# A fused transformer kernel's last attention: two sets of scores issued earlier, the first batch's softmax sums and divisions issued later

## The edit

On TensorE, `attn1_scores(b, 2)` stands ahead of `attn1_queries(b + 1)` and not behind it (turns 1 and 2; in turn 3 there are no queries), and `attn1_scores(b + 1, 0)` stands ahead of `heads(b - 1)` of the turn before (turns 2 and 3). On VectorE, the four sums of turn 0 stand behind the four tails and not one behind each. On GpSimd the four divisions of turn 0 stand behind the moments of the last tails, at the start of the attention's own loop. ScalarE's order is as it was.

```diff
@@ ffn_gpsimd
                     attn1_keys(pool, 1)
-                    for j in range(TT):
-                        attn1_divide(pool, 0, j)
                 after(pool, f_var, i, TT, TT)
@@ ffn_vector
                     moments(order, j, [x_tile])
                     add_eps(j).then_inc(f_var, 1)
-                    if i == LAST:
-                        attn1_invert_sum(dve, s_order, 0, j)
                 order.end()
+            for j in range(TT):
+                attn1_invert_sum(dve, s_order, 0, j)
@@ attn1_gpsimd
             for b in range(B):
                 if 1 <= b < LAST:
                     attn1_keys(pool, b + 1)
+                if b == 0:
+                    for j in range(TT):
+                        attn1_divide(pool, 0, j)
                 add_bias(b)
                 values(b)
@@ attn1_tensor
                 if b == 0:
                     pe.wait_ge(c_sub, TT)
-                else:
+                elif b == 1:
                     attn1_scores(pe, b, 0)
-                    if b == 1:
-                        fold()
+                    fold()
+                if b:
                     attn1_scores(pe, b, 1)
                 gate_part(pe, b)
                 if b < LAST:
@@
                     project(b - 2, 0)
                     project(b - 2, 1)
+                if b:
+                    attn1_scores(pe, b, 2)
                 if b < LAST:
                     attn1_queries(pe, b + 1)
                 if b:
-                    attn1_scores(pe, b, 2)
                     probabilities(b - 1, 0, 2)
                     attn1_scores(pe, b, 3)
                     probabilities(b - 1, 2, 2)
@@
                 if b >= 1:
                     probabilities(b - 1, 6, 2)
+                    if b < LAST:
+                        attn1_scores(pe, b + 1, 0)
                     heads(b - 1)
```

## The computation

```python
def _L1_xattn_ref(q, k, v, mask, ...):          # q: (4, 512, 256); k, v: (4, 64, 256)
    qh, kh, vh = (proj(q, Wq, bq), proj(k, Wk, bk), proj(v, Wv, bv))    # 16 heads of 16
    scores = jnp.einsum('bhqd,bhkd->bhqk', qh, kh) / jnp.sqrt(jnp.float32(D_K))
    scores = jnp.where(mask == 0, jnp.float32(-1000000000.0), scores)
    attn = jax.nn.softmax(scores, axis=-1)
    x = jnp.einsum('bhqk,bhkd->bhqd', attn, vh)
    ...
x = x + _L0_ffn_ref(_layernorm(x, axis=-1), ...)
x = x + _L1_xattn_ref(_layernorm(x, axis=-1), ctx_1024, ctx_1024, mask_1x1xSxS2_ik1, ...)
x = x + _L1_ffn_ref(_layernorm(x, axis=-1), ...)                        # the experts
```

## The kernel as it stood

| what | value |
|---|---|
| time, median of 3 | 794.04 us |
| the profiled execution: its own time / its span | 790.77 us / 789.0 us |
| busy: TensorE, VectorE, ScalarE, GpSimd | 739.6, 451.9, 265.9, 183.5 us |
| mean granted TensorE clock | 0.99 |
| chain that ended last, by engine | PE 80%, DVE 11%, issue 3%, ACT 2% |
| the 4 tails with the sums of turn 0 on VectorE | 520.38 to 537.73 us |
| one set of scores on TensorE (L1361 and L1365 in the chain) | 1.06 + 0.22 us |
| one batch's queries on TensorE (L1416 in the chain) | 3.43 us |
| one tile's sum and reciprocal on VectorE (L1385, L1386) | 1.14 + 0.25 us |
| one tile's maximum and subtraction in the chain (L1376, L1377) | 1.14 + 1.22 us |
| TensorE begins turns 2 and 3 (first set of scores) | 554.81, 576.10 us |
| last heads of turn 3's loop on TensorE | 593.01 us |

### Profiler output for the unedited kernel

How to read it: one execution, slowest core, us unless ns; L and a number is a source line. 1 busy time by engine, 2 the same in 40 slices (tenths; PEclk the granted TensorE clock), 3 DMA queues, 4 the chain that set the end, 5 groups by cost and what they waited for, 6 DMA issues and landing times.

```text
span 789.0 us, 11308 instructions
## 1 busy us (share of the span) xinstructions
PE 739.6 (94%) x4168; PEld 574.1 (73%) x4168; DVE 451.9 (57%) x867; ACT 265.9 (34%) x488; POOL 183.5 (23%) x183
## 2 busy tenths in 40 slices
PE   5999999999999999999999999998977699999995
PEld 3666576678888888888889887775655597777664
DVE  4565479888972663356425642779798742333331
ACT  3434133143511251125212522166566332223221
POOL 3022235551020011001200120028664222222221
PEclk9999999999999999999999999999999899999999
DMA  8980800003200000000000000000923879799850
GB/s 317 385 270 15 358 1 1 0 1 127 89 1 2 2 3 2 2 2 2 2 2 2 2 2 15 1 2 1 401 80 108 289 255 312 258 288 303 299 184 8
DMA packets 21726, 86.64 MB, mean 110 GB/s; under 512 B 3229, under 2 KB 12384, under 8 KB 16352
## 3 DMA queue, kind: packets, MB, share of 16 engines
q1 hardware_dynamic: 19088, 78.18, 28.3%
q0 software_dynamic: 2560, 7.34, 2.7%
HBM read 79.22 MB, written 18.35 MB: 124 GB/s over the span
## 4 chain that ended last, share of the span: by engine, by line
PE 80%; DVE 11%; issue 3%; ACT 2%; DMA 1%; POOL 1%; SPq 0%; DVEq 0%; POOLq 0%
PE ps L1196 40%; PE ps L2266 8%; PE ps L2232 5%; PE ps L596 5%; PE ps L547 4%; PE ps L2224 3%; PE ps L533 2%; DVE head_sum L1385 2%; PE ps L625 1%; DVE head_max L1376 1%; DMA xs<-rows,token_in 1%; PE ps L1361 1%; PE ps L541 1%; PE ps L1416 1%; PE ps L649 1%
## 5 line engine op out<-in xcount | busy, mean ns | idle before, releaser
L1282 ACT ACTIVATE f_raw<-ps,cols 128x512 f32<-128x512 f32 x96 | 66.2, 690 | 224.5 <-PE ps L1196 209.3
L1196 PE MATMUL ps<-f_hb_hi,fh 128*128 128x512 f32 x256 | 100.5, 393 | 0.0
L1196 PE MATMUL ps<-f_ha_hi,fh 128*128 128x512 f32 x256 | 99.8, 390 | 0.0
L1196 PE MATMUL ps<-f_hb_lo,fh 128*128 128x512 f32 x256 | 99.7, 389 | 0.0
L1196 PE MATMUL ps<-f_ha_lo,fh 128*128 128x512 f32 x256 | 99.6, 389 | 0.0
L2266 PE MATMUL ps<-ew,hT 128*128 (+1 forms) x304 | 69.2, 380 | 2.2 <-ACT hT L2319 1.8
L2266 PEld LDWEIGHTS ps<-ew,hT 128*128 128x128 f32 (+1 forms) x304 | 50.3, 170 | 15.0 <-issue 4.1
L1316 DVE CAST f_ha_hi<-f_raw 128x512 fp32r<-128x512 f32 x32 | 14.0, 438 | 79.0 <-ACT f_raw L1282 79.0
L1196 PEld LDWEIGHTS ps<-f_hb_hi,fh 128*128 128x128 f32 x256 | 48.1, 188 | 11.8 <-issue 1.9
L1196 PEld LDWEIGHTS ps<-f_hb_lo,fh 128*128 128x128 f32 x256 | 48.0, 188 | 10.1 <-issue 0.2
L1196 PEld LDWEIGHTS ps<-f_ha_hi,fh 128*128 128x128 f32 x256 | 48.1, 188 | 9.9
(11 more groups left out here) (342 smaller groups left out, 1418.1 us busy)
## 6 DMA issues: line engine op xcount, KB each, us to landing
ew<-in_ew SPq DMA_DIRECT2D x27, 1028.0 KB, 6.8
fh<-fh_copy SPq DMA_DIRECT2D x2, 4096.0 KB, 14.8
ew<-in_ew SPq DMA_DIRECT2D x1, 8192.0 KB, 23.7
b_rows<-in_eb SPq DMA_DIRECT2D x14, 256.0 KB
fw<-fw_copy SPq DMA_DIRECT2D x3, 1024.0 KB, 6.8
x_res<-in_x SPq DMA_DIRECT2D x4, 512.0 KB, 10.6
rows<-x_res SPq DMA_DIRECT2D x4, 512.0 KB, 3.4
rows<-xn_e SPq DMA_DIRECT2D x4, 512.0 KB, 3.0
```

Of the source, the lines that this page charges most:

```text
L1196: ins = nc.tensor.matmul(out, *((xk, wk) if swap else (wk, xk)), start=(k == 0 and part == 0), stop=(k == w.shape[1] - 1 and part == 1))
L1282: nc.scalar.activation(f_raw[:, m % 3, :], ps[:, ring_bank(n), :], ACT.Silu if m < KH else ACT.Gelu, scale=col(("w1_s", "h1_s", "h2_s")[m ...
```

## On the chip

Run time went down by 0.7%.

The changed kernel took 787.64 us (median of 13 executions, 786.08 to 793.81) where the kernel before took 793.69 us (13 executions, 790.67 to 799.08): ratio 0.993, 95% interval 0.9905 to 0.9955, or 5.6 us (3.6 to 7.5) of 793.7. The profiled execution took 787.64 us with a span of 785.9 us, 3.1 us less than the 789.0 us of the profiled execution before.

The account below looks back on a forecast made before the run. TensorE was taken to bound the whole span, but VectorE and ScalarE the chain in this stage. Turn 3's first maximum 2.8 us earlier gave 794.04 - 2.8, about 791.2 us, range 788.8 to 793.3.

Parts of the forecast that it names:

- The tails, about 4 us: Feed-forward tails: all four residual additions take 0.42 us, so VectorE reaches turn 1's first maximum about 4 us before 537.64 us.
- Turn 2's first scores fill TensorE's gap, and turn 2 begins some 4 us early: Turn 2's start: scores fill TensorE's 1.35 us idle, ending VectorE's 2.82 us wait; first maximum some 4 us before 556.20 us.
- The third scores of turn 2, a small gain against later queries: Turn 2: the 2.51 us idle before 565.40 us goes, queries come 1.28 us later, fourth maximum starts 3.2 us earlier.
- Turn 3's first maximum 2.8 us earlier, handed on to the end: Turn 3's first maximum, at 577.62 us, moves up 2.8 us, handed on to routing, gathering and the experts.
- The sum "794.04 - 2.8, about 791.2 us": Whole kernel: the 2.8 us at turn 3's first maximum, taken off 794.04 us, gives about 791.2 us.
- The way to a slower time: Attention turns: queries delay ScalarE's copies by 1.28 us, ScalarE's order sets turn ends; about 796.6 us, chance of slower 0.05.

Follow-up runs that it names:

- the tails alone: Only the sums and divisions of turn 0 moved behind the tails, TensorE in its old order, against the kernel before: 793.0 us against 792.96 us, ratio 0.9992.

## Looking back

### Why the prediction was right in its mechanism and too small in its size

**The main cause.** The kernel became faster because the softmax divisions of turn 0 on GpSimd no longer run beside the residual additions of the last feed-forward tails on VectorE, and because TensorE's new order lets two thirds of the time so won reach the end of the attention's loop. Three additions took 1.95 us each beside a division and take 0.42 us now. Three times 1.53 is 4.59 us, and turn 1's first maximum came 4.56 us earlier, counted from the first tail's addition. The second and third slow additions of the kernel before, each beside its division:

```profile
528.45 1.90 POOL L1522 TENSOR_TENSOR c_first<-c_first,head_sum 128x1024 f32<-128x1024 f32 x1 [2.78 <-DVE head_sum L1386]
...
528.68 1.95 DVE L1336 TENSOR_TENSOR x_res<-x_res,f_tmp 128x256 f32<-128x256 f32 x1
...
533.13 1.90 POOL L1522 TENSOR_TENSOR c_first<-c_first,head_sum 128x1024 f32<-128x1024 f32 x1 [2.78 <-DVE head_sum L1386]
...
533.36 1.95 DVE L1336 TENSOR_TENSOR x_res<-x_res,f_tmp 128x256 f32<-128x256 f32 x1
```

Of the 4.56 us TensorE's new order keeps two thirds: the last heads of the attention's loop come 3.02 us earlier, in two traces of the changed kernel alike. With its old order some 1.2 us are kept, an estimate from a trace at a lower clock (57.17 us to turn 3's first maximum, less 1.58 us for the clock, against 56.78 us before). Neither part alone shows a gain: with the sums and divisions moved alone the kernel took 793.0 us and with TensorE's order changed alone 791.9 us, against 792.96 us before on the same chip, and both intervals include no gain (they allow at most 2.7 and 2.9 us). With both, the ratio was 0.993.

The Trainium skill, "SBUF — State Buffer", section "Who interferes with whom", says: "A DVE instruction with two SBUF inputs contends with a GpSimd instruction that reads SBUF". The trace agrees: the addition with both inputs in SBUF took 1.95 us and ended about when the division did (524.00 + 1.95 = 525.95 against 523.76 + 1.91 = 525.67), while the sums, with one input, took 1.16 us beside the divisions.

**The tails, about 4 us: right.** 4.56 us from tail to maximum, 4.87 us by position; 0.3 of that is only that the tails began 0.31 us earlier in that execution.

**Turn 2's first scores fill TensorE's gap, and turn 2 begins some 4 us early: right.** It began 4.37 us earlier. With these scores put back behind the heads, the 2.82 us wait came back and turn 3 began 1.50 us later.

**The third scores of turn 2, a small gain against later queries: right.** The forecast had the fourth maximum of turn 2 3.2 us earlier, net of the delay; it came 3.34 us earlier. The wait of 2.51 us moved, rather than went, to 2.55 us ahead of the fourth scores. Still, with the third scores put back behind the queries turn 3 began 0.76 us later.

**Turn 3's first maximum 2.8 us earlier, handed on to the end: nearly right.** It came 3.02 us earlier in the stage and 3.33 us by position. The experts' first products started 3.36 us earlier, and the span ended 3.1 us earlier.

**The sum "794.04 - 2.8, about 791.2 us": the step that failed.** The term of 2.8 us, which the stage shows as 3.0, stood for the whole change of the time, and was taken off the median of three executions. Measured were 6.05 us between the medians and 3.6 to 7.5 us by the ratio; 787.64 us lies 1.2 us below the range. The stage's 3.0 us lie below that interval. A second comparison, with both kernels on one chip, gave 3.56 us between the medians and 4.7 us by the ratio (2.4 to 7.0). There the fastest executions differ by 3.29 us and those with a mean granted clock of 0.988 or more by 3.74 us. So the change is worth 3 to 4 us in like executions of that chip; in the first comparison the fastest differ by 4.59 us. The rest may lie in how many executions have such a clock: 15 of 25 of the changed kernel and 19 of 52 of the kernel before where it was recorded, but these are in part from different chips, and on the one chip they shared it was 6 of 12 against 8 of 23. Whether the change causes this, or chance does, stays open. For the change speaks that the changed kernel kept a clock of 1.00 in turn 1 when its tails came late, at 525.16 us, where three kernels with only a part of the change, their tails also after 524.8 us, fell to 0.69 to 0.91; but that is one execution, and the only trace of the kernel before has early tails.

**The way to a slower time, in which later queries delay ScalarE's copies and these set each turn's end: the delay is there, the loss is not.** ScalarE's second copy of the queries came 0.51 us later in turn 1 and 1.19 us later in turn 2 than with the third scores behind the queries, and yet turn 3 began 0.76 us sooner. The 1.35 us lost in turn 2 came with the early first scores. From its first maximum to turn 3's, turn 2 took 22.8 to 23.1 us in every kernel that had the first scores ahead of the heads, wherever its third scores stood, and 21.4 us in every kernel that had not. The early first scores let VectorE begin turn 2 2.91 us sooner (30.99 against 33.90 us). TensorE reached the heads no sooner (30.65 against 30.66 us) and its second scores, behind them, only 1.19 us sooner (32.51 against 33.70 us), and turn 3 began only 1.50 us sooner. For in the changed kernel the chain that ended last runs through TensorE and ScalarE up to VectorE's sum at 570.38 us (start, us, what):

```profile
559.08 3.65 PE ps L1414 x8
...
562.75 0.70 ACT c_qT L1426
...
569.40 0.95 ACT c_tok L1760
...
570.38 1.23 DVE head_sum L1383
```

In the kernel before it had gone over to VectorE at 565.40 us, at turn 2's third maximum. VectorE's waits for ScalarE's exponentials rose from 0.2 to 1.9 us, and were 0.9 us with the third scores put back.

### What to carry to other kernels

Look for VectorE instructions with two SBUF inputs whose duration differs from one copy to the next; here four equal additions took 0.42, 1.95, 1.95 and 1.95 us, and work of GpSimd that nobody needed for several us was the reason. Taking such a cost out may give little until the next engine's order lets the time through, so the two edits have to be tried together. An engine that begins a turn sooner does not end it sooner by as much, if another engine sets the end: here 2.91 us at turn 2's start became 1.50 us at turn 3's. A difference between two traces' stages says what a change is worth in one execution; the base to take it from needs more than three executions when they spread over 1% with the granted clock.

### What the runs showed of the hardware

The instructions ahead of the change's place, the same in all kernels, took 4 to 5 us more in some executions. The windows of the kernel before and of the one with the tails alone at 40 to 50 us (the last three columns are granted clock, DMA share and GB/s):

```profile
core 0: us, PE busy (x) PEld busy (x) DVE busy (x) ACT busy (x) POOL busy (x), PEclk, DMA share, GB/s
...
40.00:50.00 10.00, 10.00 (x41) 6.67 (x38) 4.00 (x6) 0.78 (x2) 1.02 (x1) 0.83 0.97 315
```

```profile
40.00:50.00 10.00, 10.00 (x32) 7.18 (x33) 0.85 (x2) 0.60 (x1) 1.02 (x1) 0.51 1.00 315
```

At 0.83 TensorE had part of the stretch at 1.2 GHz, at 0.51 nearly all of it, and the rest at 2.4 GHz; from 30 to 40 us it had been busy for 8.20 and 8.21 us of 10. The four traces with 0.83 here had their tails at 520.5 to 520.9 us, the four with 0.50 to 0.62 at 524.9 to 525.8 us. The Trainium skill, "TensorE: Matmul & The Clock Gate", section "What's actually happening", names two states of that clock, 1.2 and 2.4 GHz, set by how busy the array has been; the traces agree with the two levels, as no stretch of 10 us shown here is below 0.50.

A fall in turn 1 costs less but is easily taken for an effect of the edit. The kernel with the third scores back reached turn 2 after 33.00 us with clocks of 0.92 and 0.91, and after 31.42 us at 1.00: 1.58 us for the same instructions. In both its traces the clock also fell in turn 3 (0.91 over 580 to 600 us, and 0.83 over 580 to 590 us), where the kernel before and the changed kernel had 1.00.
